# Exponentials, marking and masking of the gate in the last stage instead of the channel stage

**Profile.** The page is one execution under the profiler, slowest core; times in us unless marked ns, Lnnn a source line. Parts: engine busy times, 40 slices in busy tenths (PEclk is TensorE's granted clock), DMA queues, the critical chain, the costliest instruction groups (busy, mean ns, idle before and its releaser), DMA issues. The chain is left out here.

```text
span 5632.0 us, 81128 instructions
## 1 busy us (share of the span) xinstructions
PE 4611.7 (82%) x18767; PEld 2731.3 (48%) x18767; DVE 3890.6 (69%) x12815; ACT 2492.4 (44%) x5675; POOL 2211.3 (39%) x3490
## 2 busy tenths in 40 slices
PE   7999999999999999999979847776777777765577
PEld 3444444444444444444433326666666666662233
DVE  6777777777777777777767646766776676672444
ACT  3444444444444444444437635555555555550000
POOL 2333232322322232223220018777777877871000
PEclk9999999999999999999999868888888888887666
DMA  1221212121221212121229985565565555549899
GB/s 47 76 74 64 78 61 77 61 75 64 75 76 63 78 60 78 60 79 60 78 86 375 399 325 190 182 198 171 168 201 179 167 186 198 165 150 341 327 414 384
DMA packets 434568, 871.35 MB, mean 155 GB/s; under 512 B 27760, under 2 KB 161328, under 8 KB 417776
## 3 DMA queue, kind: packets, MB, share of 16 engines
q1 hardware_dynamic: 429552, 857.75, 43.4%
q0 software_dynamic: 4608, 9.45, 0.6%
HBM read 429.83 MB, written 437.26 MB: 154 GB/s over the span
## 5 line engine op out<-in xcount | busy, mean ns | idle before, releaser
L526 PE MATMUL psum<-basis,herm 128*128 128x512 f32 x4608 | 2146.7, 593 | 0.0
L526 PEld LDWEIGHTS psum<-basis,herm 128*128 128x128 f32 x4608 | 817.1, 191 | 736.1 <-issue 620.9
L692 DVE SCALAR_TENSOR_TENSOR basis<-z,basis 128x512 f32<-128x512 f32 x1792 | 1142.7, 685 | 0.0
L566 ACT ACTIVATE t_tm<-psum,shift,rstd 128x128 f32<-128x128 f32 x1024 | 384.8, 456 | 1210.3 <-DVE shift L678 1210.3
L665 DVE BATCH_NORM_STATS2 sub_stats<-psum 128x6 f32<-128x128 f32 x2048 | 454.4, 284 | 420.3 <-PE psum L512 420.3
L1046 ACT ACTIVATE tokens<-psum,shift_t,root_t 128x128 f32<-128x128 f32 x1024 | 385.4, 459 | 699.0 <-POOL shift_t L1111 570.2
L1018 PE MATMUL psum<-band,blur_in 128*128 128x320 f32 (+4 forms) x2944 | 657.2, 377 | 1.7 <-ACT blur_in L1046 1.7
L622 POOL TENSOR_TENSOR var_eps<-moments,eps_t 128x4 f32<-128x4 f32 x256 | 51.1, 200 | 1516.0 <-DVE moments L670 1516.0
L1018 PEld LDWEIGHTS psum<-band,blur_in 128*128 128x128 f32 x2944 | 538.7, 208 | 111.9 <-issue 17.1
L625 POOL TENSOR_TENSOR rstd<-var_eps,minus_half 128x4 f32<-128x4 f32 x512 | 573.8, 1121 | 45.0 <-POOL var_eps L622 9.5
L978 PE MATMUL psum<-ident,x_ring 128*128 128x128 f32 x2048 | 337.0, 304 | 230.1 <-ACT tokens L1046 101.9
(11 more groups left out here) (135 smaller groups left out, 6183.7 us busy)
## 6 DMA issues: line engine op xcount, KB each, us to landing
chunk<-wx_dram SPq DMA_DIRECT2D x40, 2048.0 KB, 19.7
x_in<-in_x_dram SPq DMA_DIRECT2D x256, 256.0 KB, 3.0
x_dram<-x SPq DMA_DIRECT2D x256, 256.0 KB, 2.1
wx_dram<-wx SPq DMA_DIRECT2D x32, 2048.0 KB, 6.6
y_dram<-chunk SPq DMA_DIRECT2D x32, 2048.0 KB, 18.7
x_ring<-x_dram SPq DMA_DIRECT2D x256, 256.0 KB, 3.0
y_ring<-y_dram SPq DMA_DIRECT2D x32, 2048.0 KB, 11.9
x_dram<-x_ring SPq DMA_DIRECT2D x256, 256.0 KB, 2.0
```

Of the source, the lines that this page charges most:

```text
L526: mm = pe.matmul(p_conv[c % 2][:], herm[:, k, :], basis[:, c % 2, k, :], start=(k == 0), stop=(k == DEG))
L566: ins = act.activation(dst[:, at], src[:, at], func, bias=bias[:, j:j + 1], scale=scale[:, j:j + 1])
L692: dve.scalar_tensor_tensor(basis[:, k, d, :], z2[:, k, :], float(CENTRE[d]), basis[:, k, d - 2, :], ALU.subtract, ALU.mult).then_inc(basis ...
```

**Old kernel.**

| what | before |
|---|---|
| median of 3 runs | 5629.66 us (5628.26 to 5634.2) |
| the profiled execution | 5633.86 us, span in the profile 5632.0 us |
| channel stage, one pair of images (from one last weighted sum, 3966.22, to the next, 4071.70) | 105.5 us |
| MATCH_REPLACE8 on 128x4096 (L1206, x15 in the stretch 2980 to 5050) | 4.41 us each |
| DVE maskings in one pair start at (us) | 4049.24, 4053.57, 4059.95, 4065.73 |
| ACT idle for the store of tokens, in one pair | 8.35 us, ends at 4010.75 |
| addition in the last stage (L1458) | about 0.67 us |

**Computes.**

```
x = x + blur(_ln_c(x))
t = _to_tokens(x)
# inside the mixture of experts, on u = _ln_t(t):
logits = einsum('bsd,ed->bse', u, gate_w) + gate_b
probs = softmax(logits, axis=1)                       # over the tokens
vals, idx = top_k(probs.transpose(0, 2, 1), 8)        # 8 tokens of each expert
pooled[b, e, :] = sum_k u[b, idx[b, e, k], :] * vals[b, e, k]
h = gelu(pooled @ weight1 + bias1, approximate=False)
out[b, e, :] = h @ weight2 + bias2
outputs[b, idx[b, e, k], :] += out[b, e, :] * vals[b, e, k]
t = t + outputs
```

**Modification.** The channel stage still computes exponentials, for their sum alone, and stores the logits as they are, at step 5 instead of 12. Marking and masking are gone from it; the 8 top values and the negated maximum of each pair are kept in SBUF by two small copies. The last stage loads the logits, computes the exponentials on ScalarE, marks and masks on VectorE (one pair ahead of the additions), and is written out without loops; TensorE waits for the masked exponentials alone, the additions wait for x3, and expert outputs are read in place instead of from a copy. Logits are reloaded before the wait for the stores.

```diff
-MASK_AT = {7: 0, 8: 1, 9: 2, 10: 3}
-TOP_AT, EXP_AT, PLACE_AT, MARK_AT, GATHER_AT, SUM_AT, POOLED_AT, STORE_AT = 3, 4, 4, 6, 6, 11, 12, 12
+INVERSE_AT = 7
+TOP_AT, EXP_AT, PLACE_AT, MARK_AT, GATHER_AT, SUM_AT, POOLED_AT, STORE_AT = 3, 4, 4, 6, 6, 11, 12, 5
...
         if pair is not None and m == STORE_AT:
-            sp.wait_ge(masked, 4 * pair + 8)
+            sp.wait_ge(logits_ready, 8 * pair + 8)
             sp.sem_inc(passed, 1)
             dst = (prob_dram[pair, :, :] if isinstance(r, int)
                    else prob_dram[bass.ds(pair, 1), :, :].rearrange("a p n -> p (a n)"))
-            sp.dma_start(dst, prob[:]).then_inc(prob_stored, 16)
+            sp.dma_start(dst, logits[:, (c // PT - 1) % 2, :]).then_inc(logits_stored, 16)
...
         def exponentials(half):
             at = slice(half * T // 2, (half + 1) * T // 2)
-            act.activation(prob[:, at], logits[:, (c // PT - 1) % 2, at], ACT.Exp, bias=minus_max[:],
+            act.activation(exp_out[:, at], logits[:, (c // PT - 1) % 2, at], ACT.Exp, bias=minus_max[:],
                            accum_out=exp_sum[:, half:half + 1]).then_inc(exp_ready, 1)
         if pair is not None and m == EXP_AT:
             act.wait_ge(minus_max_ready, pair + 1)
-            act.wait_ge(prob_stored, 16 * pair + 16)
+            if not isinstance(pair, int) or pair:
+                act.wait_ge(exp_ready, 2 * pair)
             exponentials(0)
             act.wait_ge(weight_ready, pair)
             act.activation(weight[:], top8[:], ACT.Exp, bias=minus_max[:]).then_inc(weight_exp, 1)
...
             if q == 0:
                 if not isinstance(coming, int) or coming:
-                    act.wait_ge(masked, 4 * coming)
+                    act.wait_ge(logits_stored, 16 * coming)
+                    if not isinstance(coming, int) or coming >= 2:
+                        act.wait_ge(row_ready, coming - 1)
             act.activation(logits[:, (c - 4) // PT % 2, q * TOK:(q + 1) * TOK], p_turned, ACT.Identity,
                            bias=gate_bias[:]).then_inc(logits_ready, 1)
...
         if m == TOP_AT:
             alone(dve, part_top_ready, 4 * pair + 4)
+            if not isinstance(pair, int) or pair:
+                alone(dve, weight_exp, pair)
             dve.max(top8[:], part_top[:].rearrange("p k n -> p (k n)")).then_inc(top_step, 1)
-            dve.wait_ge(top_step, 3 * pair + 1)
+            dve.wait_ge(top_step, 2 * pair + 1)
             dve.tensor_scalar(minus_max[:], top8[:, 0:1], -1.0, None, ALU.mult).then_inc(minus_max_ready, 1)
+            values = (top_values[:, pair, :] if isinstance(pair, int)
+                      else top_values[:, bass.ds(pair, 1), :].rearrange("p a k -> p (a k)"))
+            dve.tensor_copy(values, top8[:]).then_inc(saved, 1)
+            dve.wait_ge(minus_max_ready, pair + 1)
+            lowest = minus_maxima[:, pair:pair + 1] if isinstance(pair, int) else minus_maxima[:, bass.ds(pair, 1)]
+            dve.tensor_copy(lowest, minus_max[:]).then_inc(saved, 1)
         if m == PLACE_AT:
             if not isinstance(pair, int) or pair:
                 alone(dve, rows_landed, 8 * 16 * pair)
             dve.max_index(place[:], top8[:], logits[:, slot, :]).then_inc(top_step, 1)
-            dve.wait_ge(top_step, 3 * pair + 2)
+            dve.wait_ge(top_step, 2 * pair + 2)
             dve.tensor_scalar(row[:], place[:], image_base[:], None, ALU.add).then_inc(row_ready, 1)
         if m == MARK_AT:
             alone(dve, exp_ready, 2 * pair + 2)
-            dve.match_replace(logits[:, slot, :], top8[:], logits[:, slot, :], LOW).then_inc(top_step, 1)
             dve.tensor_tensor(exp_sum[:, 2:3], exp_sum[:, 0:1], exp_sum[:, 1:2], ALU.add).then_inc(exp_inv_ready, 1)
-        if m in MASK_AT:
-            at = slice(MASK_AT[m] * QUARTER, (MASK_AT[m] + 1) * QUARTER)
-            if MASK_AT[m] == 0:
-                dve.wait_ge(exp_inv_ready, 3 * pair + 1)
-                dve.reciprocal(exp_inv[:], exp_sum[:, 2:3]).then_inc(exp_inv_ready, 1)
-                dve.wait_ge(top_step, 3 * pair + 3)
-            dve.scalar_tensor_tensor(prob[:, at], logits[:, slot, at], LOW, prob[:, at], ALU.is_equal, ALU.mult)\
-               .then_inc(masked, 1)
-            if MASK_AT[m] == 1:
-                dve.wait_ge(exp_inv_ready, 3 * pair + 2)
-                dst = sum_inv[:, pair:pair + 1] if isinstance(pair, int) else sum_inv[:, bass.ds(pair, 1)]
-                dve.tensor_copy(dst, exp_inv[:]).then_inc(exp_inv_ready, 1)
-                dve.wait_ge(weight_exp, pair + 1)
-                dve.tensor_scalar(weight[:], weight[:], exp_inv[:], None, ALU.mult).then_inc(weight_scaled, 1)
+        if m == INVERSE_AT:
+            dve.wait_ge(exp_inv_ready, 3 * pair + 1)
+            dve.reciprocal(exp_inv[:], exp_sum[:, 2:3]).then_inc(exp_inv_ready, 1)
+            dve.wait_ge(exp_inv_ready, 3 * pair + 2)
+            dst = sum_inv[:, pair:pair + 1] if isinstance(pair, int) else sum_inv[:, bass.ds(pair, 1)]
+            dve.tensor_copy(dst, exp_inv[:]).then_inc(exp_inv_ready, 1)
+            dve.wait_ge(weight_exp, pair + 1)
+            dve.tensor_scalar(weight[:], weight[:], exp_inv[:], None, ALU.mult).then_inc(weight_scaled, 1)
...
-        late = pair_of(r, c)[0] is not None and c % PT in (PLACE_AT + 1, MARK_AT + 1)
+        late = pair_of(r, c)[0] is not None and c % PT == PLACE_AT + 1
         if late and has(0):
             add_blur()
...
-    def step(r, c):
-        q = RING * r + c
+    for q in range(PAIRS):
         for img in range(2):
             sp.wait_ge(out_ready, (2 * q + img + 1) * IMG_TILES)
-            sp.sem_inc(passed, 1)
-            b = 2 * q + img
-            dst = out_img[b, :, :] if isinstance(b, int) else out_img[bass.ds(b, 1), :, :].rearrange("a p n -> p (a n)")
-            sp.dma_start(dst, x3_in[c][:, img, :]).then_inc(out_stored[c], 16)
-        if not isinstance(q, int) or 1 <= q < PAIRS + 1 - RING:
-            sp.wait_ge(out_stored[(c - 1) % RING], 32 * (r + (c - 1) // RING + 1) + OUT_BASE)
-            sp.sem_inc(passed, 1)
-            load_pair(sp, r, c - 1 + RING)
-    for c in range(RING):
-        step(0, c)
-    with sp.Fori(1, FULL - 1) as r:
-        for c in range(RING):
-            step(r, c)
-    for q in range(RING * (FULL - 1), PAIRS):
-        step(q // RING, q % RING)
+            sp.dma_start(out_img[2 * q + img, :, :], x3_in[q % RING][:, img, :]).then_inc(out_stored[q % RING], 16)
+        if 1 <= q < PAIRS + 1 - RING:
+            load_logits(sp, q - 1 + RING)
+            sp.wait_ge(out_stored[(q - 1) % RING], 32 * ((q - 1) // RING + 1) + OUT_BASE)
+            load_x3(sp, q - 1 + RING)
...
 def tensor_e(pe):
-    def step(r, c):
-        q = RING * r + c
-        pe.wait_ge(chosen_ready, q + 1)
-        pe.wait_ge(pair_loaded[c], 48 * r + 48 + PAIR_BASE)
+    pe.wait_ge(outputs_ready, 2)
+    for q in range(PAIRS):
+        pe.wait_ge(prob_ready, STEPPED + 2 * q + 2)
         for img in range(2):
             half = slice(img * E, (img + 1) * E)
             for t in range(IMG_TILES):
                 n = (2 * q + img) * IMG_TILES + t
-                if not isinstance(n, int) or n >= 8:
+                if n >= 8:
                     pe.wait_ge(out_ready, n - 7)
-                pe.matmul(banks[t][:], chosen[half, c, :], prob_in[half, c, t * TOK:(t + 1) * TOK],
+                pe.matmul(banks[t][:], outputs[half, q, :], prob_in[half, q % RING, t * TOK:(t + 1) * TOK],
                           start=True, stop=True).then_inc(spread, 1)
...
 def vector_e(dve):
+    def select_again(q):
+        c = q % RING
+        dve.wait_ge(exp_e_ready, STEPPED + 2 * q + 2)
+        dve.match_replace(prob_in[:, c, :], top_values[:, q, :], prob_in[:, c, :], LOW).then_inc(marked, 1)
+        dve.wait_ge(marked, STEPPED + q + 1)
+        for h in range(2):
+            at = slice(h * (T // 2), (h + 1) * (T // 2))
+            dve.scalar_tensor_tensor(prob_in[:, c, at], prob_in[:, c, at], LOW, exp_e[:, q % 2, at],
+                                     ALU.is_equal, ALU.mult).then_inc(prob_ready, 1)
+    select_again(0)
     dve.wait_ge(outputs_loaded, 64)
     dve.tensor_tensor(outputs[:], outputs[:], b2_in[:].unsqueeze(1).to_broadcast([P, PAIRS, O]), ALU.add)\
        .then_inc(outputs_ready, 1)
     dve.wait_ge(outputs_ready, 1)
     dve.tensor_tensor(outputs[:], outputs[:], sum_inv[:].unsqueeze(2).to_broadcast([P, PAIRS, O]), ALU.mult)\
-    dve.wait_ge(outputs_ready, 2)
-    def choose(r, c):
-        q = RING * r + c
-        src = outputs[:, q, :] if isinstance(q, int) else outputs[:, bass.ds(q, 1), :].rearrange("p a o -> p (a o)")
-        dve.tensor_copy(chosen[:, c, :], src).then_inc(chosen_ready, 1)
-    def add(r, c):
+    for q in range(PAIRS):
+        if q + 1 < PAIRS:
+            select_again(q + 1)
+        dve.wait_ge(pair_loaded[q % RING], 32 * (q // RING) + 32 + PAIR_BASE)
         for img in range(2):
             for t in range(IMG_TILES):
```

(91 more changed lines are left out.)

**Estimate beforehand.** It took GpSimd to bound the channel stage where the change acts, and DMA the last stage. 5630 - 38 (stretching) + 5 (copies) + 4 (last stage) = 5601, less 6 for waits on moments: 5595 us, between 5560 and 5625.

**Effect.** The kernel now needs 3.0% more time.

The changed kernel takes 5800.93 us (median of 4 runs, 5785.9 to 5807.69) beside 5628.96 us for the kernel before: a ratio of 1.0301, 95% interval 1.0278 to 1.0324. It is slower by 172 us. The profiled execution took 5796.88 us, with a span of 5795.1 us.

The account below looks back on a forecast made before the run.

Parts of the forecast that it names:

- 20 us, under the 25.6 us that DMA needs for a pair. It is hidden except at the start.: Last stage: 4.4 + 4.9 us of added VectorE work beside 16 additions of 0.67 us per pair stays hidden under DMA.
- The maskings cost more than VectorE's time.: Channel stage: maskings stretch GpSimd instructions that start as one runs; removing them takes about 38 us off GpSimd's path.
- the sum for the channel stage: Channel stage: 38 us less stretching, 5 us back for copies, so 33 us less.
- the copies: Channel stage: two tiny copies per pair on VectorE, behind the token-store stall, about 0.3 us x 16, 5 us back.
- the waits on moments: GpSimd's waits on moments: VectorE's freed time shortens a few of them, 6 us less.
- The marking runs while GpSimd works through its own step and its gathers, so I expect nothing from it.: Channel stage: taking the marking, about 4.4 us of VectorE per pair, away gains nothing.
- About 13 us more: Start of the last stage: marking and masking of pairs 1 and 2 delay additions, stores and first reloads, about 13 us.
- about 9 us go: End of the last stage: TensorE no longer waits for x3, saving about 9 of 19.7 us after the last landing.
- The strongest way to the other side: 2 MB store delays ScalarE 4 us in 16 pairs, start costs 13, no end gain: about 5665 us; slower: 0.10.

**Why the prediction was wrong.**

**The main cause.** The change made the last stage a closed ring of one pair: the load of the logits is asked for after the additions of a pair, and the marking and masking that need it stand, in VectorE's program, before the additions of the next pair. Load 12.0 us, exponentials 3.9, marking and masking 9.0, additions 15.4 and 0.4 to issue the next load, with rounding, are the 40.8 us a pair that were measured, where the kernel before had 25.6 (its last additions of four pairs in a row end 102.3 us apart) and full DMA engines. The last stage took 203 us more; the channel stage gave 39 back. That it is this ring was shown three ways: with the load asked for one pair earlier, and all work kept, the period fell to 27 us and the kernel to 0.9965 of the one before; with marking and masking put behind the additions instead, it fell to 29; with both left out and the order kept, it fell by their own 9 us, to about 32, and stayed above the 25.6 of the kernel before.

**"20 us, under the 25.6 us that DMA needs for a pair. It is hidden except at the start."** This is the step that failed: the prediction gave the last stage 4 us more, and it took 203 more. It compared what each engine has to do in a pair, and took the largest as the pace. VectorE's work was right: 9.0 us and sixteen additions of 0.69; with their waits for TensorE the additions take 15.4 us, and 24.4 in all are still under 25.6. But a pace set by the busiest engine holds only where the others can run ahead of it, and that has to be read from the program: when is the input of this work asked for, and what stands before it in its engine's order. The prediction had noted that marking and masking "stand before additions and hold back the stores and the first reloads", put it at 13 us, once, and did not see that the reload so held back is the input of the next marking, which closes the ring in every pair. The change's own diff has both lines.

**"The maskings cost more than VectorE's time."** This holds, and the sum for the channel stage was met: 33 us less with the copies counted, 39 with the waits on moments, measured 39.1. That it was met so closely is luck, because two of its terms were off in opposite directions, by 9 us and by 14. The stretching of GpSimd's small operations that went away is 47 us and not 38: 22.2 in `root_c` (280.0 us busy before, 257.8 after) and 16.2 in `eps_sum_c` (67.1 and 50.9), but also 7.8 in `shift_t` (58.7 and 50.9), which was left out, and 0.5 in `shift_c`. And GpSimd's waits on VectorE's moments, which were to fall by 6 us, rose from 202.2 to 210.6 (207.0 with the logits asked for early). So by GpSimd's own rows the gain is stretching that was taken away, and its waits on VectorE did not become shorter.

Two more kernels, with the logits asked for early, took this apart. With the four maskings put back, GpSimd's small operations were busy for 54 us more, its wait for moments stayed (205.7 us beside 207.0), and the channel stage took 44.4 us more. With MAX8 over the same elements and of the same duration in their place nothing was stretched, but GpSimd waited 22.5 us longer for moments, and the stage took 16.4 us more. So a masking acts on GpSimd in two ways, by stretching it and by bringing the moments later, and the two overlap: while GpSimd is stretched it does not wait for the moments as well. The 28 us between the two kernels are what the stretching adds on top of VectorE's time; what it would cost without that time, no run shows.

**What is stretched.** The maskings read two operands from SBUF, MAX8 one, and only the first lengthens GpSimd's small instructions, by about 1.1 us at most for a masking of 1.22 us. The Trainium skill, "SBUF — State Buffer", section "SBUF: two separate sides", says that a VectorE instruction with two SBUF inputs and a GpSimd instruction that reads SBUF exclude each other for the whole instruction, whichever comes first; "Who interferes with whom" there adds that VectorE with at most one SBUF input does not contend outside its 2-port modes. As to which instructions contend the traces agree: with two inputs the mean of `root_c` is 1.096 us, with one it is 1.007. That VectorE gives way when GpSimd comes first, they do not show: all 64 maskings took 1.21 to 1.22 us, and one that began 0.46 us after a `root_c`, by the profile's start times, left that at 1.01 us too.

**"The marking runs while GpSimd works through its own step and its gathers, so I expect nothing from it."** Right: with marking put back in the channel stage, 4.41 us a pair and 70.6 us in all, the stage took 1.8 us more, less than equal stages differ by.

**The gain at the end and the cost at the start.** "About 13 us more" at the start and "about 9 us go" at the end were both of the right sign and too small. The last stage in three parts, by the ends of the last additions of a pair in VectorE's timelines:

| part of the last stage, us | before | changed | changed, logits asked for early |
|---|---|---|---|
| first matmul to the end of the fourth pair | 74.9 | 126.1 | 98.6 |
| the next eleven pairs | 280.5 | 448.0 | 293.0 |
| the last pair, to the end of the span | 32.9 | 17.4 | 17.9 |
| sum | 388.3 | 591.5 | 409.5 |

Even with the ring opened the start costs 24 us, the eleven pairs 12.5 (26.6 us each instead of 25.5), and the end gives 15 back: 21 us more, against the 4 of the prediction. In the changed kernel the eleven pairs alone cost 167.5.

**The strongest way to the other side.** It named the 2 MB store ahead of the stores of tokens, and a total of 5665 us. The direction came true and the mechanism did not: over the channel stage ScalarE waited 130.3 us for stores of tokens after the change and 128.8 before, 14 times in each.

**What a repeated gap means.** VectorE sat idle for 16.4 us in every pair of the changed kernel's last stage. The Trainium skill, "Perfetto Trace Analysis", section "Optimization Strategy", says that the same gap repeating on the engine that should be saturated can mean too little SBUF or PSUM for the next tile; the section also asks to find what the gap waits for and to make it start sooner. Here the second was the cure and memory was not short: the same three buffers, with one load asked for earlier, brought the gap to at most 5.8 us.

Open: why VectorE's time is felt when it is spent at steps 7 to 10 (16 us for 78) and not when it is spent at step 6 (2 us for 71) was not tried further, and the terms of the two small copies and of the earlier store were not measured by themselves.

**What to carry to other kernels.**

When work is moved into a pipelined stage, compare more than each engine's total with the pace: write down, for the moved work, which instruction asks for its input and what stands between that and the work in each engine's order, and count how many tiles the way round spans. A ring of three buffers is one deep if the load is asked for after tile q and its first use stands before tile q+1. The sign in a profile is that no engine is busy all the time, the DMA engines are not full either, and the chain's pieces over one tile add up to the period; the cure is to ask earlier, before any work is made cheaper.

**What the runs showed of the hardware.**

A VectorE instruction with two SBUF operands (128x1024, 1.22 us) stretched small GpSimd instructions of 0.20 and 1.01 us to as much as 1.32 and 2.08 us, was not lengthened itself (1.21 to 1.22 us, 64 times), and one with a single operand and the same duration left them at 0.20 and 1.01. Sixty-four such instructions put 54 us on GpSimd and 44 on the channel stage; with the single operand they cost 16, through 22.5 us more in which GpSimd waited for VectorE. Adding 4.4 us of VectorE a pair at the step of GpSimd's gathers changed next to nothing, and 4.9 us a few steps later cost about 1 us a pair.

TensorE's granted clock was 0.57 to 0.62 in the starved last stage, with gaps of about 21 us in every pair, and 0.64 in the same stage before, with gaps of 5 to 7 us: close to the lower of its two levels (1.2 of 2.4 GHz) in both. The clock explains little of the loss: a matmul piece took 0.88 us on average after and 0.85 before, which over the stage is 303.5 us of busy TensorE instead of 290.8.
